# Mixing matrices of the first two tiles by a masked product, those of the others spread step by step

**Trace summary.** How to read it: one execution, slowest core, us unless ns; L and a number is a source line. 1 busy time by engine, 2 the same in 40 slices (tenths; PEclk the granted TensorE clock), 3 DMA queues, 4 the chain that set the end, 5 groups by cost and what they waited for, 6 DMA issues and landing times.

```text
span 175.8 us, 4039 instructions
## 1 busy us (share of the span) xinstructions
PE 165.2 (94%) x1251; PEld 160.8 (91%) x1251; DVE 150.4 (86%) x615; ACT 50.8 (29%) x139; POOL 5.9 (3%) x18
## 2 busy tenths in 40 slices
PE   6978498999999999999999999999999999999991
PEld 4767498999999999999999999999999999999980
DVE  6598889888888888898888888888889988888893
ACT  3589952122222122122221222222222222212210
POOL 7211000000000000000000000000000000000000
PEclk9999999999999999999999999999999999999997
DMA  2885001334333322232233333333222222341105
GB/s 62 227 194 135 4 0 62 119 123 121 119 119 123 122 95 98 105 115 87 99 119 119 119 119 119 119 119 119 83 104 112 102 89 108 119 119 62 63 0 179
DMA packets 15001, 18.55 MB, mean 106 GB/s; under 512 B 5672, under 2 KB 6312, under 8 KB 14992
## 3 DMA queue, kind: packets, MB, share of 16 engines
q1 hardware_dynamic: 14896, 18.45, 32.2%
q0 software_dynamic: 96, 0.00, 0.0%
HBM read 10.05 MB, written 8.39 MB: 105 GB/s over the span
## 4 chain that ended last, share of the span: by engine, by line
PE 79%; DVE 8%; ACT 6%; DMA 2%; issue 2%; SPq 1%; DVEq 0%; ACTq 0%
PE ps L605 54%; PE ps L594 15%; PE ps L615 4%; PE ps L616 4%; ACT agg_bd L296 3%; PE ps L621 2%; DMA mix_raw<-in_L_cond_weight_dram 2%; DVE xb L450 1%; ACT w_copy L284 1%; ACT y_hi L312 1%; DVE o_sb L476 1%; SPq L173 1%; PE ps L574 1%; DVE hs L461 1%; DVE ga L439 0%
## 5 line engine op out<-in xcount | busy, mean ns | idle before, releaser
L605 PE MATMUL ps<-wT_hi,y_hi 128*128 128x328 f32 (+1 forms) x256 | 49.9, 317 | 2.4 <-ACT agg_bd L296 2.2
L605 PE MATMUL ps<-wT_hi,y_lo 128*128 128x328 f32 (+1 forms) x256 | 44.8, 297 | 0.0
L605 PE MATMUL ps<-wT_lo,y_hi 128*128 128x328 f32 (+1 forms) x256 | 44.8, 297 | 0.0
L605 PEld LDWEIGHTS ps<-wT_hi,y_hi 128*128 128x128 f32 x256 | 36.5, 189 | 3.2 <-ACT agg_bd L296 2.5
L605 PEld LDWEIGHTS ps<-wT_lo,y_hi 128*128 128x128 f32 x256 | 37.8, 188 | 0.0
L605 PEld LDWEIGHTS ps<-wT_hi,y_lo 128*128 128x128 f32 x256 | 37.7, 188 | 0.0
L594 PE MATMUL ps<-agg_bd,x_sb 128*128 (+1 forms) x256 | 33.7, 275 | 0.6 <-ACT agg_bd L296 0.6
L594 PEld LDWEIGHTS ps<-agg_bd,x_sb 128*128 128x128 f32 x256 | 31.2, 191 | 1.0 <-ACT agg_bd L296 1.0
L312 ACT ACTIVATE y_hi<-ps 128x512 fp32r<-128x512 f32 x32 | 19.1, 598 | 43.3 <-PE ps L594 43.3
L450 DVE SCALAR_TENSOR_TENSOR xb<-w_sum,agg_b,x_sb 128x512 f32<-128x512 f32 x32 | 23.9, 746 | 0.0
L423 DVE TENSOR_TENSOR y_lo<-ps,y_hi 128x512 fp32r<-128x512 f32 x32 | 21.9, 683 | 1.2 <-ACT y_hi L312 1.2
(11 more groups left out here) (96 smaller groups left out, 139.0 us busy)
## 6 DMA issues: line engine op xcount, KB each, us to landing
x_sb<-in_x_dram SPq DMA_DIRECT2D x32, 256.0 KB, 2.7
out_dram<-o_sb SPq DMA_DIRECT2D x31, 256.0 KB, 2.0
w_nat<-in_L_ffn_W_base_dram SPq DMA_DIRECT2D x4, 256.0 KB, 3.7
out_dram<-o_sb SPq DMA_DIRECT2D x2, 128.0 KB, 2.0
w_sb<-in_L_cond_W_dram SPq DMA_DIRECT2D x2, 64.0 KB, 2.2
mix_raw<-in_L_cond_weight_dram SPq DMA_DIRECT2D x4, 32.0 KB
ga_nat<-in_L_ffn_A_dram SPq DMA_DIRECT2D x1, 128.0 KB
b_nat<-in_L_ffn_B_dram SPq DMA_DIRECT2D x4, 32.0 KB, 4.0
```

Of the source, the lines that this page charges most:

```text
L605: last = nc.tensor.matmul(out, y[:, k % 2, c], w[:, c, cols], start=(term == 0 and c == 0), stop=(term == 2 and c == C - 1))
```

**Old kernel.**

| | before |
|---|---|
| time, median of 3 runs | 177.84 us (177.72 to 178.73) |
| profiled execution, time | 177.57 us |
| profiled execution, span | 175.8 us |
| PE busy | 165.2 us (94%) |
| DVE busy | 150.4 us (86%) |
| ACT busy | 50.8 us (29%) |
| GpSimd (POOL) busy | 5.9 us (3%) |

**Reference program.**

```python
h = gelu(cond @ W0 + b0); h = gelu(h @ W1 + b1)
att = softmax(h @ W2 + b2)                                   # [128, 8]
agg_w = einsum("bk,koi->boi", att, weight)                   # [128, 32, 32]
y = einsum("boi,bih->boh", agg_w, x) + (att @ bias_k)[:, :, None]
base = y @ W_base.T                                          # 512 x 512
w_dense = top-2 of softmax(y @ gate_W.T), renormalised       # 8 experts
h = einsum("td,erd->ter", y, A) * w_dense * 2.0              # rank 8 each
out = x + base + einsum("ter,eor->to", h, B)
```

**Patch.** The mixing matrices of tiles 0 and 1 are made by two products each: mix_w is loaded with (k, o) pairs on the partitions, the attention is repeated over o by a product and masked, and DVE masks the result into the block diagonal. The others are still computed by the eight products, in two sets of four; ACT copies these to SBUF (`agg_c`) and spreads them from there: tiles 2 and 3 ahead of step 1, tiles 4 to 7 in steps 1 and 2, tiles 8 to 31 in steps 3 to 6. The rounding of the mixing weights moves from DVE to POOL, the row sums of W_base from ACT to POOL and DVE, and ACT's queue issues the loads of W_base, A and the gate. W_base is turned in the order 2, 3, 1, 0. Steps 0 and 1 are written out on PE and DVE. B is loaded in runs of 128 bytes, in place of 32. The filler products of PE during its early waits are changed in shape and number.

```diff
-    FIRST, OTHERS = slice(0, 2), slice(2, TILES)
+    EARLY = 2
+    FIRST, SECOND, THIRD = slice(2, 4), slice(4, 8), slice(8, TILES)
+    KC = K * CH // P
+    KH = K // KC
+    TURNS = (2, 3, 1, 0)
...
-        WT = (2, 3, 6, 7)
+        WT, AG, BD = (4, 7, 4, 5), (3, 5), (1, 3)
...
+            sp.dma_start(mix_ko[:], mix_w.rearrange("(c k) o i a -> (k o) c (i a)", c=KC)).then_inc(ko_in, 16)
+            sp.wait_ge(raw_zeroed, 2)
...
-            for a in range(C):
-                if a == 2:
-                    sp.dma_start(ga_nat[0:ER, :], lora_a.rearrange("e r d -> (e r) d")).then_inc(ga_in, 16)
-                    sp.dma_start(ga_nat[ER:GA, :], gate_w).then_inc(ga_in, 16)
-                sp.dma_start(w_nat[:, a], w_base[a * P:(a + 1) * P, :]).then_inc(w_in[a], 16)
...
+            for k in range(2):
+                sp.dma_start(x_sb[:, k], x_tiles[k]).then_inc(x_in[k], 16)
+            sp.dma_start(b_nat[:].rearrange("p e q r -> p e (q r)"),
+                         lora_b.rearrange("e (p q) r -> p e (q r)", q=C)).then_inc(b_in, 16)
...
+            los = slice(P // 2, P)
+            pool.wait_ge(mix_in, 16 * PARTS)
+            nc.gpsimd.tensor_copy(mix_parts[:, 0:CH], mix_raw[:, 0:CH]).then_inc(mix_hi_ready, 1)
+            pool.wait_ge(mix_hi_ready, 1)
+            nc.gpsimd.tensor_tensor(mix_parts[los, 0:CH], mix_raw[los, 0:CH], mix_parts[los, 0:CH].bitcast(f32),
+                                    ALU.subtract).then_inc(mix_parted, 1)
...
+            for n, pair in enumerate((slice(2, 4), slice(0, 2))):
+                pool.wait_ge(w_in[pair.start], 16)
+                pool.wait_ge(w_in[pair.start + 1], 16)
+                nc.gpsimd.tensor_tensor(w_half[:, pair], w_nat[:, pair, 0:HALF], w_nat[:, pair, HALF:D],
+                                        ALU.add).then_inc(wpart_step, 1)
...
+                src = agg_c[o * CH:(o + 1) * CH].rearrange("p a n -> p (a n)") \
...
+            act.dma_start(ga_nat[0:ER, :], lora_a.rearrange("e r d -> (e r) d")).then_inc(ga_in, 16)
+            act.dma_start(ga_nat[ER:GA, :], gate_w).then_inc(ga_in, 16)
+            for a in (2, 3):
+                act.dma_start(w_nat[:, a], w_base[a * P:(a + 1) * P, :]).then_inc(w_in[a], 16)
...
+            w_hi(0)
             yhi(1, 1)
+            agg_copy(0)
...
+            agg_copy(1)
             act.wait_ge(bT_ps, 1)
-            nc.scalar.activation(bT_hi[:], ps[:, 7, :], ACT.Copy).then_inc(b_hi_ready, 1)
-            act.wait_ge(gasum_ps, 1)
-            nc.scalar.activation(ga_sum[:], ps[:, 2, P:P + GA], ACT.Copy).then_inc(gasum_ready, 1)
-            act.wait_ge(wsum_ps, 1)
-            nc.scalar.activation(w_sum[:], ps[:, 3, :], ACT.Copy).then_inc(wsum_ready, 1)
+            nc.scalar.activation(bT_hi[:], ps[:, YT, :], ACT.Copy).then_inc(b_hi_ready, 1)
+            act.wait_ge(aggc_ready, 2)
+            act.wait_ge(bd_zeroed, 2)
+            spread(FIRST, (0, 1))
...
+            exp_gap(0, 0)
+            spread(FIRST, (2, 3))
+            act.wait_ge(wsum_ps, 1)
...
+            def step(t, k, last):
+                copy_hsT(t - 1, (k - 1) % SLOTS)
                 exp_gap(t, k)
+                if 1 <= t <= 2:
+                    spread(SECOND, (2 * t - 2, 2 * t - 1))
+                elif 3 <= t <= 6:
+                    spread(THIRD, (t - 3,))
                 if not last:
                     yhi(t + 2, k)
 
-            for k in range(SLOTS):
-                step(k, k, k == 0, False)
-            with act.Fori(1, GROUPS - 1) as g:
+            def steady(t, k):
+                copy_hsT(t - 1, (k - 1) % SLOTS)
+                exp_gap(t, k)
+                yhi(t + 2, k)
+
+            for t in range(1, 2 * SLOTS):
+                step(t, t % SLOTS, False)
...
+            dve.wait_ge(ko_in, 16)
+            nc.vector.tensor_copy(mix_kos[:], mix_ko[:].rearrange("p c (s i) -> p c s i", s=1)
+                                  .to_broadcast([P, KC, SPT, CH])).then_inc(kos_ready, 1)
...
+            dve.wait_ge(same_ready, 2)
+            dve.wait_ge(rep_ps, 1)
+            for t in range(EARLY):
+                per_o = ps[:, 0, 0:KC * EARLY * SPT].rearrange("p (c t s a) -> p t c s a", c=KC, t=EARLY, a=1)[:, t]
+                nc.vector.tensor_tensor(
+                    att_o[:, t], per_o.to_broadcast([P, KC, SPT, CH]),
+                    same_o[:].rearrange("p (c s o) -> p c s o", c=1, s=1).to_broadcast([P, KC, SPT, CH]),
+                    ALU.mult).then_inc(att_o_ready, 1)
+            for t in range(EARLY):
+                dve.wait_ge(bd_ps, t + 1)
+                nc.vector.tensor_tensor(
+                    agg_bd[:, t], ps[:, BD[t], 0:P].rearrange("p (s o) -> p s o", o=CH),
+                    same_s[:].rearrange("p (s a) -> p s a", a=1).to_broadcast([P, SPT, CH]),
+                    ALU.mult).then_inc(bd_ready, 1)
...
             ylo(0, 0)
-            spread(OTHERS)
+            w_lo(1)
+            w_lo(0)
             ylo(1, 1)
-            dve.wait_ge(b_hi_ready, 1)
-            nc.vector.tensor_tensor(bT_lo[:], ps[:, 7, :], bT_hi[:].bitcast(f32), ALU.subtract).then_inc(b_lo_ready, 1)
             dve.wait_ge(gasum_ready, 1)
             dve.wait_ge(aggb_ready, SPT)
             dve.wait_ge(ones_ready, 4)
+            choose(0, 0, OB)
+            dve.wait_ge(b_hi_ready, 1)
+            nc.vector.tensor_tensor(bT_lo[:], ps[:, YT, :], bT_hi[:].bitcast(f32), ALU.subtract).then_inc(b_lo_ready, 1)
+            dve.wait_ge(wpart_step, 4)
+            nc.vector.reduce_sum(w_col[:], w_half[:, :, 0:HALF // 4], AX.X).then_inc(wcol_ready, 1)
+            scale(0, 0)
+            choose(1, 1, OB + 1)
             dve.wait_ge(wsum_ready, 1)
+            residual(0, 0, 0)
+            ylo(2, 2)
+            residual(1, 1, 0)
+            finish(0, 0, 0, True, OA, OB)
+            scale(1, 1)
+            ylo(3, 3)
...
+            pe.wait_ge(att_step, 3)
+            for c in range(KC):
+                per_o = att_k[:, c * KH:(c + 1) * KH].rearrange("p k o -> p (k o)")
+                last = nc.tensor.matmul(ps[:, 0, c * EARLY * SPT:(c + 1) * EARLY * SPT], per_o, ident[:, 0:EARLY * SPT],
+                                        start=True, stop=True)
+            last.then_inc(rep_ps, 1)
+            turn_w(1)
+            pe.wait_ge(kos_ready, 1)
+            for t in range(EARLY):
+                pe.wait_ge(att_o_ready, t + 1)
+                for c in range(KC):
+                    per_s = mix_kos[:, c].rearrange("p s i -> p (s i)")
+                    last = nc.tensor.matmul(ps[:, BD[t], 0:P], per_s, att_o[:, t, c].rearrange("p s o -> p (s o)"),
+                                            start=c == 0, stop=c == KC - 1)
+                last.then_inc(bd_ps, 1)
...
+            def step(t, k, turn, spreads=0):
+
                 pe.wait_ge(yhi_ready, t + 1)
-                if peeled and not first:
-                    pe.wait_ge(b_lo_ready, 1)
-                if not peeled:
-                    pe.wait_ge(half_ready, t - 1)
+                pe.wait_ge(half_ready, t - 1)
                 base(t, k, ps[:, OB + k % 2, 0:HALF + GA], slice(HALF, WIDE)).then_inc(ga_done, 1)
-                if first:
-                    sums()
-                    turn_b()
-                    pe.wait_ge(agg_by_act, 4 * SPT)
-                    pe.wait_ge(agg_by_dve, 4 * SPT)
-                else:
-                    turn_hs(t - 1, (k - 1) % SLOTS)
-                if not peeled:
-                    pe.wait_ge(out_ready, t - 1)
+                turn_hs(t - 1, (k - 1) % SLOTS)
+                pe.wait_ge(out_ready, t - 1)
                 out, cols = ps[:, OA + k % 2, 0:HALF], slice(0, HALF)
-
-
                 base(t, k, out, cols, range(2))
-                if not first:
-                    lora(t - 1, (k - 1) % SLOTS, OA + (k - 1) % 2, OB + (k - 1) % 2)
+                lora(t - 1, (k - 1) % SLOTS, OA + (k - 1) % 2, OB + (k - 1) % 2)
                 base(t, k, out, cols, range(2, 3))
+                if spreads:
+                    pe.wait_ge(spread_done, spreads * OPB * SPT)
                 mix(t + 2, (k + 2) % SLOTS, turn + (1 if k >= SLOTS - 2 else 0))
...
+            pe.wait_ge(bd_ready, 1)
             mix(0, 0, 0)
+            pe.wait_ge(w_lo_ready, 1)
+            turn_w(0)
+            pe.wait_ge(bd_ready, EARLY)
             mix(1, 1, 0)
+            pe.wait_ge(attT_ready, 1)
+            pe.wait_ge(mix_parted, 1)
+            aggregate(0)
+
+            high, low = slice(HALF, WIDE), slice(0, HALF)
+            pe.wait_ge(yhi_ready, 1)
+            pe.wait_ge(w_lo_ready, 2)
+            pe.wait_ge(ga_lo_ready, 1)
+            base(0, 0, ps[:, OB, 0:HALF + GA], high).then_inc(ga_done, 1)
+            pe.wait_ge(mixb_ready, 1)
+            nc.tensor.matmul(ps[0:CH, 2, 0:BATCH], mix_parts[:, CH], attT[:], start=True, stop=True).then_inc(aggb_ps, 1)
+            pe.wait_ge(gacol_ready, 1)
```

(185 more changed lines are left out.)

101 lines of the change are left out of this document (43 added, 58 removed).

**Effect.** The edit cost 4.1% of the run time.

The changed kernel takes 185.62 us (median of 4 runs, 184.17 to 186.34), the kernel before 178.12 us beside it: 1.041 times as long, 95% interval 1.037 to 1.045. The ratios of this document are taken over fast runs alone, so they can differ by up to 0.7% from the quotient of the medians. The profiled execution took 184.17 us, with a span of 182.3 us against 175.8 us.

What follows compares the result with a forecast made beforehand. PE works without a gap from step 2 on, so the change could only shorten the start or open new gaps in the steps. Step 2 some 4.9 us earlier, less 2.8 given back, about 2.1 us: 175.7 us, range 173.8 to 177.9.

Steps and rivals of the forecast that it cites:

- the first linear product starts about 2.4 us earlier: Start: the masked product needs neither the eight products nor the first spread (1.61 us), so about 2.4 us gained from 16.06 us.
- PE's wait of 2.23 us for the large copies: Before step 2: ACT's large copies leave the path ahead of tile 0's low half, removing PE's 2.23 us wait.
- perhaps 0.3 us more: Rest of steps 0 and 1: still bounded by gate, residual and copies of tiles 2 and 3; perhaps 0.3 us gained.
- the mixes of tiles 4 and 8 come 1.3 and 1.5 us late: Steps 2 and 6: mixes wait for ACT's late copies, eight small ones (1.3 us), then four of 32x192 (1.5 us).
- The way to the other side: Start: attention, masks and POOL's slower rounding chain up, first product only 0.5 us earlier; two holds eat the rest, 178.2 us.

**Why the prediction was wrong.**

The prediction was 175.7 us, 2.1 us faster; the kernel took 185.62 us, 7.5 us slower. The main cause is that ACT makes the copies for tiles 4 and 8 at the end of steps 2 and 6 (a step is PE's work on one tile), whose last work on PE needs them. PE stands there for 1.58 and 1.84 us, the two holds, and steps 2 to 6 take 27.60 us in place of 23.49 us. With those copies moved earlier, and nothing else changed, the kernel took 180.94 us: 4.7 of the 7.5 us gone. In its trace steps 2 to 6 are 3.27 us shorter than in the change; where the other 1.4 us lie is not shown. They would fit the half clock that follows the hold of step 6 in three other traces and cost 1.58 us there, but in neither kernel was a run near the median traced. Most of the rest is the late start: with POOL's subtraction moved behind the attention and the loads of W_base put back as well, it took 178.42 us, 1.002 times the kernel before. (The subtraction is POOL's part in the rounding of the mixing weights.)

Point by point:

- Forecast: the first linear product starts about 2.4 us earlier. This is the step that failed: it started 3.66 us later (19.72 in place of 16.06 us). That is 6.1 of the 8.6 us by which the forecast missed the change of the span. The sum took off the eight products and the first spread and put at nothing what the change moves into their place: the loads, POOL's subtraction and the repeated attention. The small loads met 1 MB of W_base that ACT's queue now sends from 2.28 us on, and the logits' first product came at 8.56 us in place of 6.51 us; with those loads back on SP's queue it came at 6.85 us. DVE's repeated attention took 2.43 us beside POOL's subtraction, and 0.35 us with the subtraction later. PE worked at half its rate up to about 17 us: eight transposes of W_base took 1.97 us, where before four took 0.60 us, and the products of the first mix take up to 421 ns there and 275 ns once it is fast.
- These limits lie behind one another. With POOL's subtraction later and nothing else, DVE was free 1.8 us sooner, but the first linear product came only 0.28 us sooner, since slow PE was still at its transposes and then took 1.91 us for the first mix, against 1.45 us. With the subtraction later, the loads back, the copies earlier and the fillers of before (products that only keep PE busy during its early waits), the first mix started 3.77 us after the softmax's exponential began, against 5.38 us before the change and 6.83 us in it. So part of the gain that was forecast can be had (1.6 of 2.4 us by these rows), and the traced run of that kernel had a span of 174.6 us; but two of its four runs took about 180 us, for a reason that is open.
- Forecast: PE's wait of 2.23 us for the large copies goes, and perhaps 0.3 us more. It went: from the first linear product to step 2 it is 12.28 us, before 14.00 us. The 1.72 us are less than the 2.5 us that were put down. The mix of tile 2 now stands 1.13 us; the trace names no releaser, but its program waits for ACT's sixteen copies for tiles 2 and 3, and they end 0.10 us before it starts.
- Forecast: the mixes of tiles 4 and 8 come 1.3 and 1.5 us late. The mechanism was right and the sizes too small: steps 2 and 6 grew by 1.85 and 2.09 us. From SBUF a copy of 32x32 takes 0.27 us where 0.22 us was put, one of 32x192 0.55 us where 0.5 us was put, and in step 6 the exponential ahead of the copies ended 3.60 us into the step where 3.41 us was put.
- Not thought of at all: what a hold may do to PE afterwards. In three traces that still have the hold of step 6, the granted clock is at half (1.2 GHz) until about 62 us, and with POOL's subtraction later steps 6 and 7 took 1.58 us more than in the profiled run of the change. That two or three of the change's own runs met the same is likely from their mean clocks (0.985, 0.985 and 0.959; the three traced runs that show it have 0.985 and 0.986) and times, but they left no trace.
- The way to the other side, a slow POOL whose own chain delays the start, named the right engine and the wrong mechanism: POOL's result was not waited for, DVE was. Its terms as stated (0.5, 2.23 and 0.3 us gained, 2.8 us given back) also add up to 177.6 us and not to the 178.2 us that was written.

**What to carry to other kernels.**

When work moves to an engine that has time, ask not only when its result is due, but which other engine it stops while it runs, and which small loads its transfers go ahead of; neither shows in its busy share. Copies that feed the last work of a step belong ahead of that step's own chain on their engine: here the order alone was worth 4.7 us of the median time. And removing one of several delays in a row may show little (POOL's subtraction alone: under 0.4 us), so take them away together before a theory is dropped.

**What the hardware showed that was not expected.**

POOL's subtraction stopped DVE whole: a cast of 16 columns, otherwise 0.17 us, took 2.29 us beside POOL's subtraction of 2.35 us, and a scaled copy of 256 columns 2.43 us in place of 0.35 us. The Trainium skill, page "SBUF — State Buffer", section "Who interferes with whom", says that copy, cast and tensor_scalar of DVE can take the pair of ports it shares with GpSimd, and that whichever of the two comes second then blocks fully until the first is done. The traces agree: DVE ended 0.04 to 0.15 us behind POOL in the four traces that show it, and each time DVE had begun second.

The granted clock read 1.00 in the start of the change, while PE's products took up to 421 ns where they take 275 ns at full rate; in the run with the copies earlier the same transposes took the same 1.97 us, and the column read 0.50. So in the start of a trace the durations of like products tell more than the column. The Trainium skill, page "TensorE: Matmul & The Clock Gate", section "Seeing it yourself", warns that the clock events of a trace have been seen to be unreliable on trn2; this case bears that out.

A hold of 1.8 us in the middle of dense work was followed by the half clock in three traces (1.83 and 1.84 us of idle time) and not in a fourth (1.84 us), so it is a price that a single profile may not show.
